# A gated cross-attention block on one core: the first V product fed from six pieces, pairwise layernorm scale, and two low parts inside a rotation

### What is the reference?

```python
# x, ctx: (8, 128, 512); 32 query heads and 8 key/value heads of width 128
def xattn(xn, ctx):                      # xn = layernorm(x)
    q, k, v = heads(xn @ wq), heads(ctx @ wk), heads(ctx @ wv)
    q, k = rope(q), rope(k)
    s = where(mask, einsum('bhgqd,bhkd->bhgqk', q, k) / sqrt(128), -1e9)
    return merge(softmax(s) @ v) @ wo

x = x + tanh(g_xattn) * xattn(layernorm(x), ctx)
h = layernorm(x)
x = x + tanh(g_ffn) * ((silu(h @ W_gate.T) * (h @ W_up.T)) @ W_down.T)   # inner width 1376
```

### What does the change do?

- The first two blocks of V weights and context 0 are loaded and split in six pieces of 128x256: four of weights, issued by SyncE, and two of context, issued by ScalarE. Each group of three matmuls of the first V product waits for its own pieces. VectorE makes their low parts.
- The identity is loaded after the first K block instead of first. The products at the start read 128 columns of zeros, which VectorE writes, and are nine instead of eight.
- Low parts of contexts 1, 3 and 5 go to VectorE and the others to GpSimd (before: 0, 2 and 5).
- The layernorm scale of rows 0 to 3 is computed for rows 0 and 1, and then for rows 2 and 3. The first of these stands ahead of context 4 on GpSimd.
- VectorE makes the low parts of rows 4 and 5 between the cosine and the sine product of the rotation (0, 0, 2), instead of behind both.

```diff
-WARM = 8
+WARM = 9
-    dve_blocks = [("v", 0, 0), ("v", 0, 1), ("k", 0, 0)] + [("o", 0, h) for h in range(HPG)]
-    pool_blocks = [blk for blk in blocks if blk not in dve_blocks]
+    dve_blocks = [("k", 0, 0)] + [("o", 0, h) for h in range(HPG)]
+    pool_blocks = [blk for blk in blocks if blk not in dve_blocks and blk[:2] != ("v", 0)]
...
-        C_DVE = (0, 2, 5)
-        C_POOL = tuple(b for b in range(B) if b not in C_DVE)
+        C_DVE = (1, 3, 5)
+        C_POOL = tuple(b for b in range(1, B) if b not in C_DVE)
+        PIECES = (("w", 0), ("c", 0), ("w", 1), ("c", 1), ("w", 2), ("w", 3))
+        silence = rope_c[:, 0, 0:P]
...
+        def piece(n):
+            kind, k = PIECES[n]
+            if kind == "w":
+                c = slice(k % 2 * 2 * P, (k % 2 + 1) * 2 * P)
+                return raw[:, k // 2, c], wv_hi[:, k, :], wv_lo[:, k, :]
+            c = slice(2 * k, 2 * k + 2)
+            return chunks(c_raw(0))[:, c, :], part(c_hi, 0)[:, c, :], part(c_lo, 0)[:, c, :]
...
         # SyncE
-            sp.dma_start(idn[:, :], ident).then_inc(ident_in, 16)
-            load_c(0)
-            load_w(("v", 0, 0))
-            load_w(("v", 0, 1))
+            for n, (kind, k) in enumerate(PIECES):
+                if kind == "w":
+                    load_piece(n)
             for b in range(1, HALF):
                 load_c(b)
             load_w(("k", 0, 0))
+            sp.dma_start(idn[:, :], ident).then_inc(ident_in, 16)
...
         # TensorE
-                    pe.matmul(bank[3][:, 0:P], idn[:, :], idn[:, :], start=True, stop=True)
+                    pe.matmul(bank[3][:, 0:P], silence, silence, start=True, stop=True)
...
                 for k in range(KC):
+                    if n == 0:
+                        pe.wait_ge(piece_lo_ok, (2, 3, 5, 6)[k])
                     mm = product(ps[:, 0:2 * P], (part(c_hi, b)[:, k, :], part(c_lo, b)[:, k, :]),
                                  (wv_hi[:, k, :], wv_lo[:, k, :]), k == 0, k == KC - 1)
...
-            pe.wait_ge(ident_in, 16)
+            pe.wait_ge(silence_ok, 1)
             keep_clock(WARM)
...
         # ScalarE
-            split_c(0)
-            split_w(("v", 0, 0))
-            split_w(("v", 0, 1))
+            load_piece(1)
+            load_piece(3)
+            for n in range(len(PIECES)):
+                split_piece(n)
...
         # VectorE
-            split_c(0)
-            split_w(("v", 0, 0))
-            split_w(("v", 0, 1))
-            split_c(2)
+            dve.memset(silence, 0.0).then_inc(silence_ok, 1)
+            for n in range(len(PIECES)):
+                split_piece(n)
+            split_c(1)
+            split_c(3)
             split_w(("k", 0, 0))
             split_v(0, 0)
             ln_stat(0, 0)
             split_v(0, 1)
             ln_stat(1, 1)
+            ln_moments(0, 0)
+            ln_moments(1, 1)
+            ln_add_eps(0, 2, 2)
             ln_stat(2, 2)
             split_v(0, 2)
             ln_stat(3, 3)
-            for b in range(HALF):
-                ln_moments(b, b)
-            ln_add_eps(0, HALF, HALF)
+            ln_moments(2, 2)
+            ln_moments(3, 3)
+            ln_add_eps(2, HALF, HALF)
...
-            rotate((0, 0, 2))
+            rope_cos((0, 0, 2))
             first_xn(4)
             first_xn(5)
+            rope_sin((0, 0, 2))
...
         # GpSimd
-            split_c(1)
-            split_c(3)
+            split_c(2)
+            ln_scale(0, 2, 1)
             split_c(4)
-            ln_scale(0, HALF, 1)
+            ln_scale(2, HALF, 2)
```

More of the change, by code:

```diff
@@ L253, in gated_cross_attention_block @@
         ident_in, tables_in, mask_in, gates_in = sem("ident_in"), sem("tables_in"), sem("mask_in"), sem("gates_in")
+        silence_ok, piece_hi_ok, piece_lo_ok = sem("silence_ok"), sem("piece_hi_ok"), sem("piece_lo_ok")
+        piece_in = [sem(f"piece_in{n}") for n in range(6)]
         x_in = [sem(f"x_in{b}") for b in range(B)]
@@ L357, in sum_at, with arrived @@
             return slice(at, at + HB)
+        def arrived(n):
+            return w_in[n % RING], 16 * (n // RING + (n % RING > 1))
         def weight_split(blk):
+            if blk[:2] == ("v", 0):
+                return piece_lo_ok, 3 * (blk[2] + 1)
             if blk in dve_blocks:
@@ L368, in _, with load_piece @@
         def _(sp):
+            def load_piece(n):
+                k = PIECES[n][1]
+                of = wv[0, k // 2][:, k % 2 * 2 * P:(k % 2 + 1) * 2 * P]
+                sp.dma_start(piece(n)[0], of).then_inc(piece_in[n], 16)
             def load_c(b):
@@ L520, in project_v @@
                 if pair == 0:
-                    context_ready(b)
-                    weights_ready(("v", 0, 1))
+                    if b >= 1:
+                        context_ready(b)
+                        weights_ready(("v", 0, 1))
                     if b >= 4:
@@ L683, in _ @@
             project_v(0, 5)
+            pe.wait_ge(ident_in, 16)
             first_transpose_x(0)
@@ L767, in split_c, with load_piece, split_piece @@
                 act.activation(part(c_hi, b), chunks(c_raw(b)), ACT.Copy).then_inc(c_hi_ok, 1)
+            def load_piece(n):
+                k = PIECES[n][1]
+                act.dma_start(piece(n)[0], ctx_t[0][:, 2 * k:2 * k + 2, :]).then_inc(piece_in[n], 16)
+            def split_piece(n):
+                whole, hi, _ = piece(n)
+                act.wait_ge(piece_in[n], 16)
+                act.activation(hi, whole, ACT.Copy).then_inc(piece_hi_ok, 1)
             def split_w(blk):
@@ L771, in split_w @@
                 kind, i, m = blk
-                act.wait_ge(w_in[n % RING], 16 * (n // RING + 1))
+                act.wait_ge(*arrived(n))
                 if kind == "v" and i >= 1:
@@ L811, in first_row @@
             def first_row(b):
-                act.wait_ge(ln_shift, b // HALF + 1)
+                act.wait_ge(ln_shift, min(b // 2, 2) + 1)
                 if b >= 2:
@@ L818, in last_row @@
             def last_row(b):
-                act.wait_ge(ln_shift, 2 + b + 1)
+                act.wait_ge(ln_shift, 3 + b + 1)
                 if b >= 2:
@@ L1082, in split_c, with split_piece @@
             def split_c(b):
-                dve.wait_ge(c_hi_ok, b + 1)
+                dve.wait_ge(c_hi_ok, b)
                 sub(part(c_lo, b), chunks(c_raw(b)), part(c_hi, b)).then_inc(c_lo_dve_ok, 1)
+            def split_piece(n):
+                whole, hi, lo = piece(n)
+                dve.wait_ge(piece_hi_ok, n + 1)
+                sub(lo, whole, hi).then_inc(piece_lo_ok, 1)
             def split_w(blk):
                 n = block_no[blk]
-                dve.wait_ge(w_hi_ok, n + 1)
+                dve.wait_ge(w_hi_ok, n - 1)
                 sub(weight(blk, False), raw[:, n % RING, :], weight(blk, True)).then_inc(w_lo_dve_ok, 1)
@@ L1141, in weight_sums @@
                 up, gate = block_no[("up", f, 0)], block_no[("gate", f, 0)]
-                dve.wait_ge(w_in[up % RING], 16 * (up // RING + 1))
-                dve.wait_ge(w_in[gate % RING], 16 * (gate // RING + 1))
+                dve.wait_ge(*arrived(up))
+                dve.wait_ge(*arrived(gate))
                 if f >= 1:
@@ L1418, in split_c @@
             def split_c(b):
-                pool.wait_ge(c_hi_ok, b + 1)
+                pool.wait_ge(c_hi_ok, b)
                 sub(part(c_lo, b), chunks(c_raw(b)), part(c_hi, b)).then_inc(c_lo_ok, 1)
@@ L1423, in split_w @@
                 n = block_no[blk]
-                pool.wait_ge(w_hi_ok, n + 1)
+                pool.wait_ge(w_hi_ok, n - 1)
                 src = {"up": raw[:, n % RING, HB:DM], "gate": s_sums}.get(blk[0], raw[:, n % RING, :])
@@ L1440, in ln_last @@
                 pool.tensor_scalar(minus_mean[:, b:b + 1], meanvar[:, b:b + 1, 0], -1.0, None, ALU.mult).then_inc(ln_var, 1)
-                pool.wait_ge(ln_var, 2 + 2 * (b + 1))
+                pool.wait_ge(ln_var, 3 + 2 * (b + 1))
                 pool.tensor_tensor(rstd[:, b:b + 1], vareps[:, b:b + 1], minus_half[:, b:b + 1],
                                    ALU.pow).then_inc(ln_rstd, 1)
-                pool.wait_ge(ln_rstd, 2 + b + 1)
+                pool.wait_ge(ln_rstd, 3 + b + 1)
                 pool.tensor_tensor(shift[:, b:b + 1], minus_mean[:, b:b + 1], rstd[:, b:b + 1],
@@ L1484, in _ @@
             split_w(("q", 0, 1))
-            ln_scale(HALF, B, 2)
+            ln_scale(HALF, B, 3)
             split_w(("q", 0, 2))
```

### Where does the old version spend its time?

One profiled execution on the slowest core, in us unless ns is written; L12 is line 12 of the kernel. 1 busy time (PEld: TensorE's weight loads), 2 busy tenths in 40 slices (PEclk: granted clock), 3 DMA queues, 4 the chain that ended last, 5 costly groups with the idle time before them and its releaser, 6 DMA issues. The chain is left out here.

```text
span 732.9 us, 11442 instructions
## 1 busy us (share of the span) xinstructions
PE 720.9 (98%) x3622; PEld 610.3 (83%) x3622; DVE 470.7 (64%) x832; ACT 485.5 (66%) x1327; POOL 386.3 (53%) x330
## 2 busy tenths in 40 slices
PE   7999999999999999999999999999999999999998
PEld 7977788888888888888888888888878788888876
DVE  5777666655566565556666555556787886768731
ACT  5889887767687775767787576767868644443231
POOL 3747565444466552546565355444688645445343
PEclk9999999999999999999999999999999999999999
DMA  9403433332333313333433323122554133221231
GB/s 312 151 30 115 145 128 97 93 98 91 100 114 118 115 58 101 101 102 103 128 101 101 106 91 107 58 73 77 174 173 123 43 88 101 72 87 61 69 130 58
DMA packets 69995, 76.85 MB, mean 105 GB/s; under 512 B 7856, under 2 KB 41264, under 8 KB 69936
## 3 DMA queue, kind: packets, MB, share of 16 engines
q1 hardware_dynamic: 69936, 76.12, 32.6%
HBM read 57.21 MB, written 18.87 MB: 104 GB/s over the span
## 5 line engine op out<-in xcount | busy, mean ns | idle before, releaser
L1452 POOL TENSOR_TENSOR q_rot<-rope_c,rope_s 128x512 f32<-128x512 f32 x64 | 82.8, 1294 | 170.2 <-DVE rope_s L1169 170.2
L1164 DVE TENSOR_TENSOR rope_c<-bank,tables 128x512 f32<-128x512 f32 x80 | 55.4, 692 | 150.0 <-ACT swap L867 150.0
L866 ACT ACTIVATE swap<-bank 64x512 f32<-64x512 f32 x80 | 47.7, 596 | 111.1 <-PE bank L482 110.8
L480 PE MATMUL bank<-xn_hi,wq_hi 128*128 128x512 f32 x256 | 102.4, 400 | 0.2
L481 PE MATMUL bank<-xn_lo,wq_hi 128*128 128x512 f32 x256 | 100.0, 391 | 0.0
L480 PE MATMUL bank<-wo_hi,ot_hi 128*128 128x512 f32 x256 | 99.8, 390 | 0.0
L482 PE MATMUL bank<-xn_hi,wq_lo 128*128 128x512 f32 x256 | 99.7, 390 | 0.0
L482 PE MATMUL bank<-wo_hi,ot_lo 128*128 128x512 f32 x256 | 99.7, 389 | 0.0
L481 PE MATMUL bank<-wo_lo,ot_hi 128*128 128x512 f32 x256 | 99.6, 389 | 0.0
L880 ACT ACTIVATE prob<-bank,nmax 128x128 f32<-128x128 f32 x256 | 89.9, 368 | 1.4 <-DVE nmax L1188 1.4
L888 ACT ACTIVATE prob<-prob,rinv 128x128 f32<-128x128 f32 x240 | 77.0, 394 | 12.6 <-DVE rinv L1192 12.5
(11 more groups left out here) (199 smaller groups left out, 1802.4 us busy)
## 6 DMA issues: line engine op xcount, KB each, us to landing
p_scratch<-turned SPq DMA_DIRECT2D x64, 256.0 KB, 2.0
pt_raw<-p_scratch SPq DMA_DIRECT2D x256, 64.0 KB, 2.0
raw<-in_w_ffn SPq DMA_DIRECT2D x55, 256.0 KB, 2.8
raw<-in_wq SPq DMA_DIRECT2D x32, 256.0 KB, 2.8
raw<-in_wo SPq DMA_DIRECT2D x32, 256.0 KB, 2.9
q_rot<-in_ctx_t SPq DMA_DIRECT2D x8, 256.0 KB, 5.5
raw<-in_wv SPq DMA_DIRECT2D x8, 256.0 KB, 2.8
raw<-in_wk SPq DMA_DIRECT2D x8, 256.0 KB, 2.8
```

The lines of the kernel that those rows point to most:

```text
L480: pe.matmul(out_ps, lh, rh, start=first, stop=False)
L866: act.activation(swap[0:P // 2, n % 2, :], ps[P // 2:P, :], ACT.Copy)
L1164: dve.tensor_tensor(heads(rope_c[:, n % 2, :]), heads(ps_rope[n % 2][:, :]), over_heads(cos_k if unit[2] == 0 else cos_q), ALU.mult).then_ ...
L1452: pool.tensor_tensor(rotated(unit), rope_c[:, n % 2, :], rope_s[:, n % 2, :], ALU.add).then_inc(rot_ok, 1)
```

### How long did it take before?

| | before |
| --- | --- |
| median of 3 runs | 734.46 us |
| profiled execution | 734.82 us |
| its span | 732.9 us |
| TensorE matmul busy | 720.9 us (98%) |
| ScalarE busy | 485.5 us (66%) |
| VectorE busy | 470.7 us (64%) |
| GpSimd busy | 386.3 us (53%) |

### What happened to the run time?

Run time stayed within half a per cent, down by 0.31%.

The changed kernel took 731.74 us (median of 11 runs, 730.9 to 733.09) beside 733.9 us for the kernel before in the same job (11 runs, 732.78 to 736.22). The ratio is 0.9969, with a 95% interval of 0.996 to 0.9979: 2.3 us faster, with 1.5 to 2.9 us in the interval.

The account below looks back on a forecast made before the run. TensorE, busy for 98% of the span, was taken to bound the kernel. Gains of 2.5 us by the second V product and 0.62 us at the transposes summed to 3.1, less 0.3 for new waits: 731.7 us, range 730.0 to 733.7.

Parts of the forecast that it names:

- The first product was to end near 7.2 us: First V product: loads cut into six pieces on two issuing engines, the last split at about 6.5 us, end it near 7.2.
- context 1 to be the limit: Second V product: context 1, split on ScalarE and VectorE, is ready at about 8.5 us and limits TensorE after the first product.
- The clock adds to this: Start of TensorE: warm-up from near 1 to about 5 us raises the clock before context 1; no separate size given.
- The gain at the end of the second V product: Context 1's product ends at about 10.0 us instead of 12.5, a gain of 2.5 us.
- Low parts of rows 4 and 5 ahead of the sine product take away the 0.62 us: Transposes of x rows 6 and 7: their 0.62 us wait for VectorE goes away through this reordering.
- The pairwise scale lets the transposes keep up: Transposes after the V products: scaling rows in pairs lets them keep up with the earlier TensorE; no separate size given.
- The feared stall between 15 and 25 us: Strongest way to no gain: context 4 and ScalarE's rows and rotations can't start earlier, TensorE stalls, 734.3 us.

### Why was the prediction right in its time, and where it missed?

The forecast was 731.7 us, with 730.0 to 733.7; the change brought the kernel from 733.9 to 731.74 us (0.9969). The main cause is that TensorE, which is busy for 98% of the span, gets its first V operands earlier: the first V product starts at 4.90 instead of 8.20 us and the third at 9.70 instead of 12.69. Nothing behind takes this back in the two traces: the lead is 3.00 us there and 3.12 at 525 us. Without any products at the start, so with the early pieces and no help from them, the kernel took 0.9968 of before, the full gain.

- The first product was to end near 7.2 us, and then context 1 to be the limit, ready at about 8.5 us: the last low part was ready at 6.9 us, the product's last matmul started at 7.33 us, and the second product waited for context 1 until 8.16 us. Right, within 0.4 us.
- "The clock adds to this": missed as a term of its own. The nine products of zeros were to raise TensorE's clock ahead of context 1, and it did rise early, at 5.3 us instead of 11.7. But the matmuls of the first product then wait for pieces, and the second for context 1. Taking away the nine products left the first product's last matmul at 7.31 us, where it had been at 7.33, cost 0.28 us at the third product, and nothing in the time. The forecast counted a clock that data had already made idle. The converse holds in the trace too: with the first blocks and context 0 loaded and split whole, and the clock high at 7.16 us, the third product was only 0.40 us behind. Early pieces and an early clock each remove most of the same wait, and do not add up.
- The gain at the end of the second V product was 3.0 us and not 2.5.
- "Low parts of rows 4 and 5 ahead of the sine product take away the 0.62 us": the sign is right, the size was off. The lead grew by 0.95 us at the transposes of rows 6 and 7, and 0.64 us of it was paid back at the next Q products, where TensorE now waits for the low parts of those rows. With this part alone undone the net loss in the trace was 0.33 us, too small for the timing (0.9958 against 0.9969).
- "The pairwise scale lets the transposes keep up": the transposes of rows 0 to 3 did keep up, losing 0.14 us. That they needed the pairs is not shown; with the scale of four rows the kernel took 0.9977, and its trace had a fall of the clock that hides the question.
- The feared stall between 15 and 25 us, by transfers that don't start earlier, did not come: context 4's low part was ready for a TensorE that came 3 us earlier.
- The forecast left out the end of the program and the place of the instruction fetches. The two traces lie 3.1 us apart in the start, against 2.3 us in the ratio. Single executions differ by more than that: two of the 11 of the changed kernel had spans of 731.1 and 731.3 us at a mean granted clock of 0.998, the others 729.1 to 730.2, and the stretch from 540 to 555 us differs by up to 2 us between single traces. Which of this makes the difference isn't shown. In agreeing to 0.1 us with the forecast, the time owes something to chance.

What stays open: how much of the 2.3 us the pieces hold by themselves. With whole blocks, and all other parts kept, 1.3 us was lost by the two ratios, and 1.8 us with the zeros drawn out to fill the gap. But in the trace only 0.43 us of a loss lies in the start, 0.64 in the middle and 1.16 in the end of the program (8.22 us from the last additions on instead of 7.06), which pieces of the first load don't act on directly. No run has the change with neither the pieces nor the products at the start, so what its other parts give alone isn't measured. An early start isn't enough either: the kernel before with twenty products of zeros was 2.3 us ahead at the third V product and took 1.003 of before.

### What carries over to other kernels?

Where the engine that bounds the kernel waits for its first operands, cut the first loads so that the first product can begin on a part, and then look at the next operand: it becomes the limit, and what is faster than it (here the clock) is worth nothing. Don't add up two cures for one wait. When a part of a change is taken out to find its share, compare the middle and the end of the program too. Kernels that differ in the start alone came to differ by 0.8 to 0.9 us through one VectorE product near 584 us and by 1 to 2 us in the end, as much as the parts under test. Another number or place of instructions, which moves the instruction fetches, is a likely reason for the second; no run isolates it.

### What did the runs show of the hardware?

- The traces list instruction fetches among the packets of the core's DMA engines. Packets of 16 KB on queue 8 came every 24 us in the mean (18 to 37) and took 0.9 to 1.7 us each. A store of 256 KB that had one beside it took 4.2 us to land where 2.0 is usual, and TensorE waited 1.53 us behind it. That the fetch is the cause is inferred from the coincidence.
- VectorE's product of two operands in SBUF took 1.60 to 1.81 us instead of 0.69 to 0.72 where it started while a GpSimd subtraction ran, and ended 0.55 us behind it.
- The end of the device time lay 7.06 to 7.08 us behind the start of the last additions in the four kernels without a queue-14 fetch near the end, and 7.35 to 9.24 us in the six with one. This is a coincidence in ten kernels; no run isolates it.
- TensorE's clock, already at 2.4 GHz, fell to 1.2 GHz behind idle times of 2.90 us (one gap) and of 0.89 and 0.50 us (two gaps among short matmuls), and stayed there from 7.7 to 11.1 and from 9.3 to 12.7 us, at 0.21 instead of 0.12 us for a matmul of 256 columns. Behind gaps of 0.58 and 0.54 us, and in another trace one of 1.91 us, it did not fall.
